# Attention probabilities split in row layout and turned by DMA transposes instead of by TensorE

## The edit

ScalarE now makes the bf16 high part straight from the row layout, as a copy scaled by the reciprocal of the sum, and VectorE makes the low part in one pass that multiplies and subtracts; both lie in one row-layout buffer per unit. SyncE issues two DMA transposes per unit, one per part, each turning 128 x 768 (or 128 x 512) bf16 from SBUF to SBUF into the layout that the product with V reads. TensorE's transposes, ScalarE's and VectorE's evictions of them and VectorE's separate scaling are gone. There are four buffers of turned probabilities instead of two. The loads of the weights of later rounds are issued by ScalarE's queue instead of SyncE's. The product with V stays in the same slots.

```diff
-    PV = LAG + 4
+    PV = 6
...
-    def pe_turn(self, pe, g, s, i):
-
-        c, U, u = self.c, self.UNITS, s - self.LAG
-        if self.has(g, U, u):
-            if i == 0:
-                self.need(pe, self.prob_done, g, U, u + 1)
-            m = u * self.TILES + i
-            self.need(pe, self.pT_hi, g, U * self.TILES, m - 1)
-            self.need(pe, self.pT_lo, g, U * self.TILES, m - 1)
-            for k in range(self.PER):
-                kb = i * self.PER + k
-                last = pe.transpose(c.bank(4 + m % 2, P, at=k * P), self.E[u % 4][:, kb * P:(kb + 1) * P], c.ident[:])
-            last.then_inc(self.turned, 1)
-
...
             if piece == 0:
-                for sem in (self.pT_hi, self.pT_lo):
-                    self.need(pe, sem, g, U * self.TILES, 4 * (q + 1) * self.TILES)
+                for sem in self.turned:
+                    self.need(pe, sem, g, 128, 32 * (q + 1))
...
-            v, pT = self.v[q % 4 // 2], self.pT[q % 2]
+            v, pT = self.v[q % 4 // 2], self.pT[q % 4]
...
-                last = pe.matmul(c.bank(6, BANK, HD), v[x][:, k, :], pT[y][:, k, :],
+                last = pe.matmul(c.bank(6, BANK, HD), v[x][:, k, :], pT[:, y * self.KB + k, :],
                                  start=i == 0, stop=i == len(steps) - 1)
...
-    def act_turned(self, act, g, s, i):
...
-            act.activation(self.pT[q % 2][0][:, i * self.PER:(i + 1) * self.PER, h * P:(h + 1) * P],
-                           self.c.bank(4 + m % 2, self.PER * P).rearrange("p (k q) -> p k q", q=P),
-                           ACT.Copy).then_inc(self.pT_hi, 1)
+    def act_prob(self, act, g, s):
+
+        U, u = self.UNITS, (s - 1) % self.UNITS
+        if self.has(g, U, s - 1):
+            self.need(act, self.recip_done, g, U, s)
+            self.need(act, self.turned[u % 4], g, 128, 32 * ((s - 1) // 4))
+            act.activation(self.probs[u % 4][:, 0:self.NK], self.E[u % 4][:], ACT.Copy,
+                           scale=self.recip[:, u:u + 1]).then_inc(self.p_hi, 1)
...
+        if live and s in (0, 1) and not (isinstance(g, int) and g == 0):
+            last = isinstance(g, int)
+            WQKV, WO = DC * self.W, GROUP * D
+            if s == 0 and not last:
+                self.need(act, self.qkv_lo, g, 4, 4)
+                self.load_qkv(act, bass.ds(g * WQKV + WQKV, WQKV))
+            if s == 1:
+                self.need(act, self.wo_lo, g, 4, 0)
+                self.load_wo(act, slice(g * WO, g * WO + WO) if last else bass.ds(g * WO, WO))
...
-    def dve_turned(self, dve, g, s, i):
...
-            dve.tensor_tensor(self.pT[q % 2][1][:, blocks, h * P:(h + 1) * P],
-                              self.c.bank(4 + m % 2, self.PER * P).rearrange("p (k q) -> p k q", q=P),
-                              self.pT[q % 2][0][:, blocks, h * P:(h + 1) * P],
-                              ALU.subtract).then_inc(self.pT_lo, 1)
+    def dve_prob(self, dve, g, s):
+
+        U, u = self.UNITS, (s - 1) % self.UNITS
+        if self.has(g, U, s - 1):
+            self.need(dve, self.p_hi, g, U, s)
+            dve.scalar_tensor_tensor(self.probs[u % 4][:, self.NK:], self.E[u % 4][:], self.recip[:, u:u + 1],
+                                     self.probs[u % 4][:, 0:self.NK], ALU.mult, ALU.subtract).then_inc(self.p_lo, 1)
+
+    def sp_slot(self, sp, g, s, live):
+
+        U, u = self.UNITS, (s - 1) % self.UNITS
+        if self.has(g, U, s - 1):
+            q = (s - 1) // 4
+            if u % 4 == 0:
+                self.need(sp, self.pv_done, g, 4, q - 3)
+            cols = slice(u % 4 * P, u % 4 * P + P)
+            self.need(sp, self.p_hi, g, U, s)
+            sp.dma_start_transpose(out=self.pT[u // 4][:, 0:self.KB, cols],
+                                   in_=self.probs[u % 4][:, 0:self.NK]).then_inc(self.turned[u % 4], 16)
+            self.need(sp, self.p_lo, g, U, s)
+            sp.dma_start_transpose(out=self.pT[u // 4][:, self.KB:, cols],
+                                   in_=self.probs[u % 4][:, self.NK:]).then_inc(self.turned[u % 4], 16)
...
             dve.reciprocal(self.recip[:, u:u + 1], self.sums[:, u:u + 1]).then_inc(self.recip_done, 1)
-            self.need(dve, self.recip_done, g, U, s)
-            dve.tensor_scalar(self.E[u % 4][:], self.E[u % 4][:], self.recip[:, u:u + 1], None, ALU.mult)\
-               .then_inc(self.prob_done, 1)
...
             self.E = [sb(f"probs{i}", [P, self.NK]) for i in range(4)]
-            self.pT = [pair(f"pT{i}", [P, self.KB, GROUP * P]) for i in range(2)]
+            self.probs = [sb(f"probs_parts{i}", [P, 2 * self.NK], BF16) for i in range(4)]
+            self.pT = [sb(f"pT{i}", [P, 2 * self.KB, GROUP * P], BF16) for i in range(4)]
...
                     self.load_qkv(sp, slice(WQKV, 2 * WQKV))
-                    load_wo(slice(0, WO))
-                    with sp.Fori(1, self.G - 1) as g:
-                        self.need(sp, self.qkv_lo, g, 4, 4)
-                        self.load_qkv(sp, bass.ds(g * WQKV + WQKV, WQKV))
-                        self.need(sp, self.wo_lo, g, 4, 0)
-                        load_wo(bass.ds(g * WO, WO))
-                    self.need(sp, self.wo_lo, self.G - 1, 4, 0)
-                    load_wo(slice((self.G - 1) * WO, self.G * WO))
+                    self.load_wo(sp, slice(0, WO))
+                    for g in range(self.G):
+                        for s in range(self.UNITS):
+                            self.sp_slot(sp, g, s, True)
+                    self.sp_slot(sp, self.G, 0, False)
```

More of the change, by code:

```diff
@@ L377, in __init__ @@
             "rot_summed": 2 * G * self.rots, "scored": 16 * G, "max_done": 16 * G, "bias_done": 16 * G,
-            "exp_done": 16 * G, "recip_done": 16 * G, "prob_done": 16 * G, "turned": 16 * G * T,
-            "pT_hi": 16 * G * T, "pT_lo": 16 * G * T, "pv_done": 4 * G, "o_hi": 4 * G, "o_lo": 4 * G,
+            "exp_done": 16 * G, "recip_done": 16 * G, "p_hi": 16 * G, "p_lo": 16 * G,
+            "turned0": 128 * G, "turned1": 128 * G, "turned2": 128 * G, "turned3": 128 * G, "pv_done": 4 * G, "o_hi": 4 * G, "o_lo": 4 * G,
             "wo_made": 8 * G, "x_done": 8 * G}
@@ L388, in __init__ @@
          self.job_made, self.job_raw, self.job_act, self.job_dve, self.job_pool, self.ms_done, self.pow_done, self.rot_summed,
-         self.scored, self.max_done, self.bias_done, self.exp_done, self.recip_done, self.prob_done, self.turned,
-         self.pT_hi, self.pT_lo, self.pv_done, self.o_hi, self.o_lo, self.wo_made, self.x_done) = found
+         self.scored, self.max_done, self.bias_done, self.exp_done, self.recip_done, self.p_hi, self.p_lo,
+         *turned, self.pv_done, self.o_hi, self.o_lo, self.wo_made, self.x_done) = found
+        self.turned = turned
     def need(self, eng, sem, g, per, more):
@@ L576, in pe_slot @@
             self.pe_job(pe, g, ahead, j, name, self.bank7_before(g, s, 0, j))
-        self.pe_turn(pe, g, s, 0)
         q, piece = (s - self.PV) // 4, (s - self.PV) % 4
@@ L595, in pe_slot @@
                 last.then_inc(self.pv_done, 1)
-        if self.TILES == 2:
-            self.pe_turn(pe, g, s, 1)
         n = (s - self.WO) // 2
@@ L732, in act_slot @@
                 self.act_job(act, g, ahead, j, name)
-        self.act_turned(act, g, s, 0)
+        self.act_prob(act, g, s)
         if live and 7 <= s < 7 + GROUP:
@@ L745, in act_slot @@
             act.activation(self.oT[q % 2][0][0:HD, :], c.bank(6, BANK, HD), ACT.Copy).then_inc(self.o_hi, 1)
-        if self.TILES == 2:
-            self.act_turned(act, g, s, 1)
         for j, name, ahead in self.slot_jobs(g, s, 1):
@@ L865, in dve_slot @@
             self.dve_add(dve, g, s)
-        self.dve_turned(dve, g, s, 0)
+        self.dve_prob(dve, g, s)
         q = (s - self.WO + 1) // 4
@@ L871, in dve_slot @@
                               ALU.subtract).then_inc(self.o_lo, 1)
-        if self.TILES == 2:
-            self.dve_turned(dve, g, s, 1)
         if not early:
@@ L949, in load_qkv, with load_wo @@
         sp.dma_start(self.c.qkv_raw[:, 0:DC * self.W], self.w_qkv[:, at]).then_inc(self.qkv_loaded, 16)
+    def load_wo(self, eng, at):
+        eng.dma_start(self.wo_raw[0:self.HD].rearrange("p h n -> p (h n)"), self.w_o[:, at]).then_inc(self.wo_loaded, 16)
     def first_load(self, sp):
@@ L996, in run @@
                 loads.append((self.mask_sb, "mask"))
+            self.w_o = w_o
             WQKV, WO = DC * self.W, GROUP * D
@@ L1001, in _ @@
                 def _(sp):
-                    def load_wo(at):
-                        sp.dma_start(self.wo_raw[0:HD].rearrange("p h n -> p (h n)"), w_o[:, at])\
-                          .then_inc(self.wo_loaded, 16)
                     for dst, name in loads:
```

## What the kernel has to compute

```
def _L1_xattn_ref(latents, context, Wq, Wk, Wv, Wo, q_norm_w, k_norm_w):   # 32 heads, 8 kv heads, 128 wide
    kv = concatenate([context, latents], axis=1)                           # 768 keys
    q, k, v = latents @ Wq, kv @ Wk, kv @ Wv;  q, k = rms_norm(q), rms_norm(k)
    probs = softmax(einsum('bhgqd,bhkd->bhgqk', qg, k) * scale)
    return einsum('bhgqk,bhkd->bhgqd', probs, v) ... @ Wo
# _L2_xattn_ref: rotary embedding and an additive mask, 512 keys, 32 heads, 8 kv heads, 128 wide
# _L3_xattn_ref: no norm, 768 keys, 16 heads, 4 kv heads, 96 wide
x = x + tanh(g_xattn[i]) * _Li_xattn_ref(_layernorm(x), ctx_4096, ...)
x = x + tanh(g_ffn[i]) * _Li_ffn_ref(_layernorm(x), ...)
```

## Where the time went without the edit

| | |
|---|---|
| time, median of 2 runs | 2049.36 us (2047.26 to 2051.47) |
| span of the profiled execution | 2048.9 us, mean granted TensorE clock 0.955 of full speed |
| TensorE matmul / weight load busy | 1744.0 us (85%) / 1116.0 us (54%) |
| VectorE, ScalarE, GpSimd busy | 1429.0 us (70%), 997.8 us (49%), 728.3 us (36%) |
| 400 to 900 us (first attention), busy of 500 us | TensorE 432.60, VectorE 347.83, ScalarE 277.53, DMA share 0.05 |
| 1100 to 1500 us (second attention), busy of 400 us | TensorE 377.18, VectorE 338.43, ScalarE 202.96, DMA share 0.10 |
| 1700 to 1900 us (third attention), busy of 200 us | TensorE 193.47, VectorE 136.39, ScalarE 111.39, DMA share 0.05 |

### One profiled run, no edit

How to read it: one execution, slowest core, us unless ns; L and a number is a source line. 1 busy time by engine, 2 the same in 40 slices (tenths; PEclk the granted TensorE clock), 3 DMA queues, 4 the chain that set the end, 5 groups by cost and what they waited for, 6 DMA issues and landing times. The chain is left out here.

```text
span 2048.9 us, 35453 instructions
## 1 busy us (share of the span) xinstructions
PE 1744.0 (85%) x12249; PEld 1116.0 (54%) x12424; DVE 1429.0 (70%) x2932; ACT 997.8 (49%) x2046; POOL 728.3 (36%) x602
## 2 busy tenths in 40 slices
PE   2778898989898989868979999999986799999758
PEld 0356555656565656534455555665553566666423
DVE  7347777676767676659378888888875476676673
ACT  1246555565656565433145455455542365555351
POOL 5534333333333342234354444434421332231051
PEclk9889999999999999999999999999998999999969
DMA  2201010101010100030101110011001110100030
GB/s 105 110 38 52 1 52 0 51 0 51 0 51 0 51 0 21 1 142 36 53 40 52 52 51 31 20 51 51 20 1 52 39 40 1 39 15 1 1 139 21
DMA packets 12081, 78.76 MB, mean 38 GB/s; under 512 B 3248, under 2 KB 3376, under 8 KB 4832
## 3 DMA queue, kind: packets, MB, share of 16 engines
q1 hardware_dynamic: 12000, 77.67, 10.3%
HBM read 76.62 MB, written 1.05 MB: 38 GB/s over the span
## 5 line engine op out<-in xcount | busy, mean ns | idle before, releaser
L726 ACT ACTIVATE l1x_probs<-psum,l1x_exp_bias,l1x_q_scale 128x768 f32<-128x768 f32 x128 | 126.8, 991 | 252.0 <-DVE l1x_exp_bias L845 251.9
L813 DVE TENSOR_TENSOR l1x_pT_lo<-psum,l1x_pT_hi 128x384 bf16<-128x384 f32 x256 | 137.4, 552 | 118.5 <-ACT l1x_pT_hi L711 117.0
L726 ACT ACTIVATE l2x_probs<-l2x_probs,l2x_exp_bias 128x512 f32<-128x512 f32 x128 | 92.5, 723 | 254.5 <-DVE l2x_exp_bias L845 254.4
L30 PE MATMUL psum<-x_normed_T_hi,round_weights_hi 128*128 128x256 bf16 (+1 forms) x736 | 201.7, 274 | 9.6 <-issue 1.9
L32 PE MATMUL psum<-x_normed_T_hi,round_weights_lo 128*128 128x256 bf16 (+1 forms) x736 | 201.3, 274 | 0.0
L31 PE MATMUL psum<-x_normed_T_lo,round_weights_hi 128*128 128x256 bf16 (+1 forms) x736 | 201.3, 274 | 0.0
L841 DVE TENSOR_REDUCE l1x_score_max<-psum 128x1 f32<-128x768 f32 x128 | 122.1, 954 | 56.1 <-PE psum L32 56.0
L824 DVE SCALAR_TENSOR_TENSOR x_state<-psum,gates,x_state 128x512 f32<-128x512 f32 x160 | 119.4, 746 | 54.8 <-PE psum L32 53.6
L888 POOL TENSOR_TENSOR round_weights_lo<-round_weights,round_weights_hi 128x1024 bf16<-128x1024 f32 (+3 forms) x80 | 137.0, 1721 | 41.8 <-ACT round_weights_hi L638 41.7
L556 PE MATMUL psum<-identity,l1x_probs 128*128 128x128 f32 x768 | 131.0, 282 | 10.2 <-DVE l1x_pT_lo L813 9.5
L711 ACT ACTIVATE l1x_pT_hi<-psum 128x384 bf16<-128x384 f32 x256 | 121.0, 487 | 21.7 <-PE psum L556 20.8
(11 more groups left out here) (390 smaller groups left out, 5427.3 us busy)
## 6 DMA issues: line engine op xcount, KB each, us to landing
round_weights<-l_qkv_dram SPq DMA_DIRECT2D x16, 1536.0 KB, 6.1
l1x_wo_raw<-l_wo_dram SPq DMA_DIRECT2D x8, 1024.0 KB, 6.0
l2x_wo_raw<-l_wo_dram SPq DMA_DIRECT2D x8, 1024.0 KB, 4.8
l3f_w_raw<-l_w_dram SPq DMA_DIRECT2D x6, 1024.0 KB, 13.3
round_weights<-l_qkv_dram SPq DMA_DIRECT2D x4, 1152.0 KB, 5.7
l1f_w_raw<-l_w_dram SPq DMA_DIRECT2D x4, 896.0 KB, 7.1
l1f_w_raw<-l_w_dram SPq DMA_DIRECT2D x2, 1792.0 KB, 9.5
l3x_wo_raw<-l_wo_dram SPq DMA_DIRECT2D x4, 768.0 KB, 6.4
```

Source lines behind the costliest of these rows:

```text
L30: pe.matmul(out, lh, rh, start=first, stop=False)
L726: act.activation(E[:], E[:] if self.mask else c.ps[:, lo:hi], ACT.Exp, bias=self.bias[:, s:s + 1], scale=scale, accum_out=self.sums[:, s:s ...
L813: dve.tensor_tensor(self.pT[q % 2][1][:, blocks, h * P:(h + 1) * P], self.c.bank(4 + m % 2, self.PER * P).rearrange("p (k q) -> p k q", q= ...
```

## Forecast, written ahead of the run

The prediction took TensorE, 87 to 97 per cent busy in the three attention stages, as the bound. Of 216 + 140 + 108 = 464 us of transposes removed, about 350 us would show, giving 1710 us, range 1610 to 2300.

## Measured

Run time went up by 1.8%.

The changed kernel took 2082.55 us (2080.01 to 2085.09) beside 2049.36 us (2047.26 to 2051.47): a ratio of 1.0181, 95 per cent interval 1.0093 to 1.027. It is slower: 1.8 per cent by the medians, 0.9 to 2.7 by the interval.

A forecast was written before the change was run, and what follows sets the result against it.

The forecast's parts named there:

- 464 us of transposes: Three attention stages: transposes removed from TensorE over 128, 128 and 64 units, 216 + 140 + 108 = 464 us.
- three quarters of that: Whole kernel: some 75 per cent of the 464 us was expected to show, about 350 us.
- Step that failed first: Three attention stages: TensorE sets the pace, working 87 to 97 per cent of them, VectorE 70 to 85.
- the waits between score, exponent and split: Attention stages: with VectorE and a few clock drops, these waits keep all but some 75 per cent of 464 us from showing.
- Step that failed second: TensorE, per unit: six transposes of 0.281 us, 1.7 us, for 768 keys; four of 0.274 us, 1.1 us, for 512.
- 1.5 us and a fixed part for a pair: Issuing queue, per unit: two 192 KB transfers take 1.5 us at the plain-load rate, plus a fixed part that overlaps.
- a pair under about 4 us fits: Issuing queue, per unit: the pair of transposing transfers fits if it costs less than about 4 us.
- The rival of the forecast: Attention queue: transposes far below plain rate, 9 and 6 us per pair, kernel about 2940 us; chance of slower 0.37.
- VectorE's new pass: VectorE, per unit of 768 keys: one added pass over the same columns, an estimated 1.1 to 1.4 us.
- VectorE's share of the three stretches: Three attention stages: VectorE works 70 to 85 per cent of them.
- the 446 us: Outside the attentions: 446 us, added to 2496 us of transfers in the slow case to reach about 2940 us.

## Afterwards

### Why the prediction was wrong

The forecast was 1710 us: 464 us of transposes leave TensorE, which was held to set the pace, and three quarters of that show. Measured were 2082.55 us, 1.8 per cent more than before.

**The main cause: the period of a unit was set by an order, not by TensorE's work.** In every slot VectorE takes a maximum and a bias, ScalarE takes the exponent and behind it in its queue the copy that makes the high part, and VectorE waits for that copy, splits, and only then goes to the next maximum. In 300 us of the changed kernel's first attention VectorE waited 100.9 us for the copy and ScalarE 106.4 us for the bias, about 2 us each per unit of 5.7 us. Over the three attentions VectorE's wait for ScalarE's copy rose from 249.0 us in the kernel before, where it copied the transposes, to 501.1 us, more than the 209 us of work that the change took off it. Work taken off TensorE is not on that loop. Moving two instructions ahead in the slot (the reciprocal before the maximum, the copy before the exponent), with the same work and the same transfers, brought the changed kernel from 2082.55 to 1930.56 us and the units from 5.69, 4.08 and 5.09 us to 5.31, 3.75 and 4.18 us.

**Step that failed first: TensorE was held to set the pace because it is busy for 87 to 97 per cent of the attentions.** In the kernel before, with two thirds of TensorE's transposes left out and all else kept, the time fell only from 2051.38 to 2022.36 us, 1.3 per cent. The sign was in the rows of before: VectorE waited for ScalarE's copy of the transposes 117.0 us in the first attention, 57.9 us in the second and 74.1 us in the third by the page, and ScalarE waited for VectorE's bias 251.9, 254.4 and 113.3 us. Two engines that wait for each other, neither of them fully busy, point to a loop. By these waits the kernel before had it already, and the change kept it; for the kernel before that is read from the waits, and the one run that tried to shorten its loop made another. The forecast named the waits between score, exponent and split, but only among what keeps a quarter of the 464 us from showing; they kept all of it.

**Step that failed second: the size, 1664 transposes at 0.28 us.** The mean of a row is the time from a matmul's start to its end, and TensorE overlaps them. TensorE's timeline of the kernel before shows what three of them hold up:

```profile
648.82 0.38 PE L592 MATMUL psum<-l1x_pT_hi,l1x_v_lo 128*128 128x512 bf16 x1
649.03 0.49 PE L556 MATMUL psum<-identity,l1x_probs 128*128 128x128 f32 x3
649.36 0.22 PE L30 MATMUL psum<-round_weights_hi,x_normed_T_hi 128*128 128x128 bf16 x1
```

The next matmul starts 0.33 us after the first of three transposes, 0.11 us for each. At that rate, an estimate, the 1664 of them held 183 us, not 464; the page's busy time of TensorE fell by 102 us (1744.0 to 1641.6). The Trainium skill ("Trainium Kernel Development and Optimization", Performance Expectations) warns that matmul busy time is a bad metric for how close a kernel is to roofline, because matmuls are pipelined. This trace agrees: 0.281 us mean, 0.11 us from start to start.

**Why slower, and not the same: argued, not shown.** Behind the exponent the loop held, for 768 keys, a copy of 0.49 us and two subtractions of 0.55 us, the second copy beside the first subtraction: about 1.6 us. It now holds a copy of 0.93 us and a split of 1.02 us, 1.95 us. The third attention, which has the least other work in its slots, went from 4.73 to 5.09 us per unit, and that sum of lengths has the same 0.36 us. TensorE's part in it is small: VectorE's waits for scores and output products there were 30.8 us before and 31.4 us after. But the first attention has the same lengths and gained a little, 5.77 to 5.69 us, with 17 us less waiting of VectorE for TensorE (83.7 to 66.3 us), so the sum does not settle it, and no run changed these lengths alone. Nor did a run put the weight loads back that the change moved into ScalarE's queue: 31 issues of 0.34 us, some 10 us in all, five of them in the third attention.

**What held.** The transfers were cheap enough: a pair takes 2.5 us of the issuing queue per slot and each transfer lands in 2.8 us; the forecast had 1.5 us and a fixed part for a pair, and held that a pair under about 4 us fits. Cutting them to one block of 128 keys, a sixth or a quarter of their size, left the changed kernel at 2075.23 us, and in the first attention the queue that issues them waited 293 of some 720 us for ScalarE's copy. The rival of the forecast, transfers as the limit at 2940 us, fell. VectorE's new pass was 1.0 to 1.1 us against an estimate of 1.1 to 1.4 us. TensorE's lower clock (0.918 for 0.955) does not explain the loss either, as far as the waits tell: over the three attentions VectorE waited for TensorE 127 us before and 118 us after. Only in the second did these waits rise by more than 1 us, from 13 to 20 us, and there they may be a part of the 10 us lost. No run held the clock.

**Smaller misreadings of the forecast.** VectorE's share of the three stretches is 68 to 85 per cent in the table, not 70 to 85. From first to last bias a unit took 5.77 us in the first attention, not 6.0, and 4.73 in the third, so that about 495 us lie outside the attentions and not the 446 us, for which the forecast gives no working. These touch the bounds and the rival, not the outcome.

**What stays open.** With the order moved the kernel stops at 1930.56 us. There VectorE waits for TensorE, 48.1 us for scores and 35.0 us for the output product in 300 us; which of TensorE's own waits stands behind that was not isolated. Which of the two moved instructions brought the gain was not tried either. Nor is it known how much of the moved order's gain the kernel before could have had: moving TensorE's turning ahead of scoring, and its copy ahead of the exponent, made a new loop through TensorE and took 2221.82 us. So what it is worth to take the transposes off TensorE, once neither kernel is held by its order, is not known.

### What to carry to other kernels

Before work is taken off the busiest engine, look at who waits for whom: two engines with large idle times that name each other point to a loop in the order of instructions. Here moving two instructions out of it brought 7 per cent, and taking 102 us of busy time off a third engine brought nothing. A new operation that feeds the next engine is worth trying ahead of the long operation whose result it doesn't need; the order has to be measured, as one such move here made a kernel 8 per cent slower. Size what a matmul holds by the distance from start to start in the timeline, not by the mean of its row.

### What the runs showed of the hardware

A DMA transpose from SBUF to SBUF held its queue for 1.21 us with 128 x 768 bf16 (192 KB) and 1.10 us with 128 x 128 (32 KB), and landed in 2.8 and 2.2 us (medians; the second of a pair held it for 1.29 and 1.23 us). Between these two sizes most of it does not depend on the size. The longest landing in the first attention was 6.9 us, and in the second 7.8 us.

The Trainium skill ("Advanced Engine Details and Errata", X-Bar Transpose (TRN2)) states that transposing transfers are as fast as regular ones, with 350 to 400 GB/s to be expected per core. No run here filled the DMA engines with transposes: at 2.8 us for 192 KB a single one comes to 70 GB/s, start and landing included.

The 640 transposes moved 109 MB (187.79 beside 78.76) in 446,464 packets under 512 bytes more than before, about 244 bytes each. The share of the queue that carries them rose from 10.3 to 33.5 per cent of the DMA engines, although 38 MB of weight loads had left it; with the transposes cut to 128 keys it was 10.1 per cent.
